# A graph network's aggregations: gathers and one-hot products replaced by dense products with a scattered graph matrix

## What was changed

The edges are no longer gathered per aggregation. Two dense matrices are made in HBM once: 6272 rows (sources) by 6272 columns (destinations) of float32, one with the weights and the self loops, one with edge counts. Each is laid out as 12 panels of 512 columns and one of 128; a partition's part of a panel is contiguous. The SP queue writes both full of zeros (the first with ones on its diagonal). GpSimd then scatters each of the 782 tiles into them with an indirect DMA that adds its 128 single float32 values to what is there. Tiles run in four streams, and in one stream each scatter waits for the one before; edges of a tile that fall on one place are summed first by a product on TensorE, and a destination that two streams share gets a column of its own, which is added later. The second matrix is cleared during the first aggregation and scattered during the next ones.

Each of the five aggregations is then, for every panel, 49 float32 products accumulated in one PSUM bank: the node table's block of 128 rows in SBUF as weights, the panel's 128x512 piece as the moving operand. Pieces of seven blocks (1.75 MB) come through a ring of four. The result is transposed (features by nodes); scaling, bias, ReLU and the layer's dense product follow per panel, beside the next panel's products. The attention is as before.

```diff
-            count_batches(passes[0], 0, table[0])
+            def load_panel(nth, i):
+                p = panel_order(nth)[i]
+                source = panel_of[COUNTS if nth == 4 else WEIGHTS][p]
+                for c, (lo, hi) in enumerate(pieces_of(p)):
+                    m = pieces_before(nth, i) + c
+                    if m >= RING:
+                        sp.wait_ge(pieces_used, m - RING + 1)
+                    sp.dma_start(ring[:, m % RING, 0:(hi - lo) * WIDTH[p]].rearrange("p (b c) -> p b c", c=WIDTH[p]),
+                                 source[:, lo:hi, 0:WIDTH[p]]).then_inc(landed[m % RING], 16)
+                    if nth == 0:
+                        zero_counts(p, lo, hi)
...
+            zero_weights()
...
+            for i in range(PANELS):
+                sp.wait_ge(built, needs[i])
+                load_panel(0, i)
...
+            def scatter(which, c, values):
...
+                for at in range(length):
+                    if which == WEIGHTS and at % TURN == 0:
+                        gp.wait_ge(placed, batches.index((c, at)) + 1)
+                    for q in range(streams):
...
+                        if done[q]:
+                            gp.wait_ge(stream_done[q], 16 * done[q])
+                        gp.indirect_dma_start(
+                            out=graph[which][:, :], out_offset=bass.IndirectOffsetOnAxis(ap=place[:, t:t + 1], axis=0),
+                            in_=values[:, t:t + 1], in_offset=None, compute_op=ALU.add).then_inc(stream_done[q], 16)
...
-            gathers(gp, 0, table[0], passes[0])
...
-            products(pe, passes[0], dense_stages(pe, gcn[1], [AGG], ["W1"], scaled(0)))
...
-            products(pe, passes[4], dense_stages(pe, sage_dense, [AGG, Y], ["Wl", "Wr"], scaled(2)))
+            stream(pe, 0, Y, beside_first)
+            stream(pe, 1, AGG, beside_second)
+            stream(pe, 2, Y, beside_third)
+            stream(pe, 3, AGG, beside_gin)
...
+            stream(pe, 4, Y, beside_sage)
...
+        def stream(pe, nth, source, beside):
+
+            for i, p in enumerate(panel_order(nth)):
+                w, bank = WIDTH[p], panel_bank(nth, i)
+                if nth * PANELS + i >= 2:
+                    pe.wait_ge(sums_read, nth * PANELS + i - 1)
+                for c, (lo, hi) in enumerate(pieces_of(p)):
+                    m = pieces_before(nth, i) + c
+                    pe.wait_ge(landed[m % RING], 16 * (m // RING + 1))
+                    for b in range(lo, hi):
+                        beside(pe, i, b)
+                        n = LAST if b == NB - 1 else P
+                        ins = pe.matmul(psum[:, bank, 0:w], source[0:n, b, :], ring[0:n, m % RING, (b - lo) * w:(b - lo + 1) * w],
+                                        start=(b == 0), stop=(b == NB - 1))
+                    ins.then_inc(pieces_used, 1)
```

More of the change, by code:

```diff
@@ L69, in build @@
     NGR = len(groups)
+    PANELS = NGR
+    EDGE_PANEL = PANELS - 1
+    ROWS_OF = P * NB
+    WIDTH = [BANK] * EDGE_PANEL + [P]
+    assert NB == EDGE_PANEL * GROUP + 1
+    PART = P
+    STREAMS = 4
+    TILES = [(c * P, P // STREAMS, STREAMS) for c in range(NT // P - 1)]
+    REST = NT - len(TILES) * P
+    TILES.append((len(TILES) * P, 8 * ceil_div(REST, 3 * 8), 3))
+    NCH = len(TILES)
+    STARTS = [first + q * length for first, length, streams in TILES for q in range(streams)]
+    PADS = len(STARTS) - 1
+    PAD = NP - PADS - 1
+    TURN = 8
+    NTP = ceil_div(NT, TURN) * TURN
+    TRASH = EDGE_PANEL * BANK + P
+    assert N <= PAD + 1 and STARTS[-1] < NT and TILES[-1][1] > P // 3
     ctx = ExitStack()
@@ L151, in build @@
         minus_row = hot[0:1, 2, :].bitcast(I32)
[L152 to L175, removed]
+        factors_t = hot[0:NB, 4:6, :]
+        row_buf = [hot[:, HOTS * k:HOTS * (k + 1), :].rearrange("p a b -> p (a b)") for k in range(2)]
         NX = 15872
@@ new lines, in build @@
+        assert parts_at + 5 * NTP // 2 <= 13960
+        batches = [(c, at) for c, (first, length, streams) in enumerate(TILES) for at in range(0, length, TURN)]
+        batch_groups = []
+        for b, (c, at) in enumerate(batches):
+            first, length, streams = TILES[c]
+            for q in range(streams):
+                for half in range(TURN // GROUP):
+                    batch_groups.append((b, q * TURN + half * GROUP, first + q * length + at + half * GROUP))
+        NG4 = len(batch_groups)
@@ L470, in build @@
[L470 to L480, removed]
-            return 16 * (nth * gathered_to(NSW) + gathered_to(b * BATCH + 1))
@@ new lines, in build, with scaled_no, chunk_counts @@
+        q_turned = sem("q_turned")
+        q_copied = sem("q_copied")
+        q_multiplied = sem("q_multiplied")
+        q_drained = sem("q_drained")
+        q_stored = sem("q_stored")
+        out_turned = sem("out_turned")
+        out_copied = sem("out_copied")
+        out_closed = sem("out_closed")
+        out_drained = sem("out_drained")
+        def scaled_no(nth, i):
+            return (nth if nth < 3 else 3) * PANELS + i + 1
+        def chunk_counts(which, c):
+            done = [0] * STREAMS
+            for first, length, streams in TILES[0:c]:
+                for q in range(streams):
+                    done[q] += min(length, NT - first - q * length)
+            return [which * sum(min(length, NT - first - q * length) for first, length, streams in TILES if q < streams) + done[q]
+                    for q in range(STREAMS)]
@@ new lines, in load_bounds, with before @@
+            def load_bounds():
+                def before(tile, n):
+                    return spread(dst_in[tile * P - 1:tile * P].rearrange("(a e) -> a e", a=1), 0, n)
+                for c, (first, length, streams) in enumerate(TILES):
+                    for q in range(streams):
+                        tile = first + q * length
+                        end = min(NTP, tile + length)
+                        if tile == 0:
+                            continue
+                        while tile < end:
+                            n = min(end, (tile // P + 1) * P) - tile
+                            sp.dma_start(bound_i[tile % P:tile % P + n, tile // P:tile // P + 1],
+                                         before(first + q * length, n)).then_inc(bounds_loaded, 16)
+                            tile += n
@@ new lines, in load_lists @@
+            def load_lists():
+                flat_row = dst_in.rearrange("(a e) -> a e", a=1)
+                for s in range(1, len(STARTS)):
+                    sp.dma_start(lists[:, L_BOUND + s - 1:L_BOUND + s], flat_row[:, STARTS[s] * P - 1:STARTS[s] * P]
+                                 ).then_inc(lists_loaded, 16)
+                for c, (first, length, streams) in enumerate(TILES):
+                    end = TILES[c + 1][0] * P if c + 1 < NCH else E
+                    sp.dma_start(lists[:, L_LAST + c:L_LAST + c + 1], flat_row[:, end - 1:end]).then_inc(lists_loaded, 16)
+                    sp.dma_start(lists[:, L_FIRST + c:L_FIRST + c + 1], flat_row[:, first * P:first * P + 1]).then_inc(lists_loaded, 16)
@@ new lines, in beside_sage, with panel_blocks, gcn_close @@
+        def beside_sage(pe, i, b):
+            if i == 0 and b % GROUP == 0:
+                pe.wait_ge(norm_sage.normed, norm_sage.before + b // GROUP + 1)
+            if i >= 1 and b == CLOSE_AT:
+                sage_turn(pe, i - 1)
+            if i >= 1 and b == LATE_AT:
+                sage_close(pe, i - 1)
+        def panel_blocks(nth, i):
+            return groups[panel_order(nth)[i]]
+        def gcn_close(pe, nth, i, name):
+            lo, hi = panel_blocks(nth, i)
+            e = nth * PANELS + i
+            pe.wait_ge(cut, e + 1)
+            if e >= 2:
+                pe.wait_ge(drained, e - 1)
+            for j in range(hi - lo):
+                ins = pe.matmul(psum[:, 2 + e % 2, j * P:(j + 1) * P], OT[:, (lo + j) * P:(lo + j + 1) * P], weights[:, WI[name], :],
+                                start=True, stop=True)
+            ins.then_inc(closed, 1)
@@ new lines, in gin_close @@
+        def gin_close(pe, i):
+            lo, hi = panel_blocks(3, i)
+            pe.wait_ge(hid_cut, i + 1)
+            pe.wait_ge(drained, 3 * PANELS)
+            if i >= 2:
+                pe.wait_ge(norm_att.var, norm_att.before + i - 1)
+            for j in range(hi - lo):
+                ins = pe.matmul(psum[:, 2 + i % 2, j * P:(j + 1) * P], hid_t[:, i % 2, j * P:(j + 1) * P], weights[:, WI["G2"], :],
+                                start=True, stop=True)
+            ins.then_inc(gin_closed, 1)
@@ new lines, in queries_turn, with queries @@
+        def queries_turn(pe, i):
+            lo, hi = panel_blocks(3, i)
+            pe.wait_ge(norm_att.normed, norm_att.before + i + 1)
+            if i >= 1:
+                pe.wait_ge(q_copied, i)
+            for j in range(hi - lo):
+                ins = pe.transpose(psum[:, 5, j * P:(j + 1) * P], Y[:, lo + j, :], ident[:, :])
```

(76 more changed lines are left out.)

1369 lines of the change are left out of this document (783 added, 586 removed).

## What the kernel has to compute

```
norm = dis[src] * ew * dis[dst]                       # self loops added, dis = 1/sqrt(weighted in-degree)
for W, b in ((W0, b0), (W1, b1), (W2, b2)):           # L0: three aggregations
    z = relu(segment_sum((z @ W)[src] * norm[:, None], dst) + b)
h = relu((x + segment_sum(ew[:, None] * x[src], dst)) @ W1 + b1) @ W2 + b2      # L1: one
# L2: attention over edges (q[src], q[dst], k of each edge; segment softmax over dst)
agg = segment_sum(x[src], dst) / max(count, 1)        # L3: one
out = agg @ W_l.T + b_l + x @ W_r.T;  out / max(norm(out), 1e-12)
# before each layer: h = relu(layernorm(x)); after it: x = x + layer(h)
```

## Where the time went without the edit

| | before |
|---|---|
| time, median of 3 (lowest to highest) | 6436.26 us (6434.48 to 6439.06) |
| span of the profiled execution | 8140.7 us |
| PE busy in the profiled span | 4013.1 us, 49% |
| PE weight loads | 2876.9 us, 35% |
| DVE busy | 3159.9 us, 39% |
| POOL busy | 4645.3 us, 57% |
| ACT busy | 1065.4 us, 13% |
| HBM read, written | 434.53 MB, 27.81 MB |

### Its profile

One profiled execution on the slowest core, in us unless ns is written; L12 is line 12 of the kernel. 1 busy time (PEld: TensorE's weight loads), 2 busy tenths in 40 slices (PEclk: granted clock), 3 DMA queues, 4 the chain that ended last, 5 costly groups with the idle time before them and its releaser, 6 DMA issues.

```text
span 8140.7 us, 111111 instructions
## 1 busy us (share of the span) xinstructions
PE 4013.1 (49%) x19975; PEld 2876.9 (35%) x20158; DVE 3159.9 (39%) x8280; ACT 1065.4 (13%) x2896; POOL 4645.3 (57%) x4696
## 2 busy tenths in 40 slices
PE   2344444344444444344334444578888873444445
PEld 1233333233333333233223333445555552333234
DVE  7222223222222222223422322368888875222223
ACT  1000000000000000000100000056666662000001
POOL 7655556555555555555555555456666644555553
PEclk7565566666565656666655665689999996666566
DMA  2111111211111111111111111145555541111111
GB/s 71 52 42 42 41 43 45 54 42 42 42 42 41 53 42 42 41 42 41 52 42 42 42 42 42 37 111 127 128 127 127 127 102 37 42 42 42 43 41 42
DMA packets 409748, 467.51 MB, mean 57 GB/s; under 512 B 116192, under 2 KB 317122, under 8 KB 409074
## 3 DMA queue, kind: packets, MB, share of 16 engines
q0 software_dynamic: 149008, 306.61, 14.8%
q1 hardware_dynamic: 215124, 132.51, 6.5%
q10 hardware_dynamic: 44958, 21.26, 1.0%
HBM read 434.53 MB, written 27.81 MB: 57 GB/s over the span
## 4 chain that ended last, share of the span: by engine, by line
issue 31%; ACTq 29%; SPq 17%; PE 16%; DVE 5%; another core or an unknown queue 2%; ACT 1%; DMA 1%; POOL 0%; DVEq 0%
ACTq L510 22%; SPq L510 14%; ACTq L503 4%; PE psum L1125 3%; PE psum L1090 3%; ACTq L574 3%; PE psum L1101 2%; PE psum L1083 2%; SPq L503 2%; PE psum L1012 1%; PE psum L1076 1%; PE psum L1068 1%; PE psum L1047 1%; SPq L627 1%
## 5 line engine op out<-in xcount | busy, mean ns | idle before, releaser
L870 POOL DMA_INDIRECT pool<-table,src_col x3800 | 3641.5, 958 | 2656.6 <-ACTq L603 1427.2
L1047 PE MATMUL psum<-pool 128*128 x8300 | 1933.5, 406 | 3447.1 <-SPq L627 1710.9
L1047 PEld LDWEIGHTS psum<-pool 128*128 128x128 f32 x8300 | 1696.5, 298 | 3933.2 <-issue 3921.8
L1828 DVE TENSOR_TENSOR work<-work,psum 128x1024 f32 x520 | 634.7, 1221 | 4432.4 <-PE psum L1053 1720.2
L1838 DVE TENSOR_SCALAR pool<-iota_f,rel_col,ew_col 128x128 f32<-128x128 f32 x3320 | 896.0, 358 | 10.0 <-DMA table<-work 3.9
L842 POOL DMA_INDIRECT gath<-table,src_col x520 | 520.7, 1001 | 348.7 <-PE psum L1076 222.2
L1037 PE MATMUL psum<-zero_rows,iota_b 128*128 128x512 bf16 x1029 | 487.7, 571 | 26.8 <-DVE work L1828 22.0
L1053 PE MATMUL psum<-zero_rows,iota_b 128*128 128x512 bf16 x868 | 445.5, 593 | 33.5 <-issue 32.2
L842 POOL DMA_INDIRECT ew_col<-table,src_col x312 | 299.2, 959 | 161.0 <-issue 79.9
L1308 ACT ACTIVATE pool<-psum 128x512 f32<-128x512 f32 (+1 forms) x104 | 55.5, 562 | 2526.9 <-issue 2444.6
L1090 PE MATMUL psum<-pool,weights 128*128 128x512 f32 x416 | 231.4, 638 | 249.0 <-issue 249.0
(11 more groups left out here) (247 smaller groups left out, 3826.7 us busy)
## 6 DMA issues: line engine op xcount, KB each, us to landing
pool<-table SPq DMA_DIRECT2D x7040, 0.5 KB
pool<-table ACTq DMA_DIRECT2D x7040, 0.5 KB
pool<-table,src_col POOLq DMA_INDIRECT x3800
pool<-edge_attr SPq DMA_DIRECT2D x832, 64.0 KB
pool<-step_masks SPq DMA_DIRECT2D x624, 48.0 KB
pool<-rel_rows SPq DMA_DIRECT2D x208, 128.0 KB
table<-work ACTq DMA_DIRECT2D x48, 256.0 KB
gath<-table,src_col POOLq DMA_INDIRECT x520
```

Source lines behind the costliest of these rows:

```text
L870: gp.indirect_dma_start(out=gath_ring[:, i % RING, :], out_offset=None, in_=source[:, :], in_offset=bass.IndirectOffsetOnAxis(ap=src_col[: ...
L1047: pe.matmul(window_sums(w)[:, bass.ds(places[s % REGS], 1), :].rearrange("p a d -> p (a d)"), hot_ring[:, s % HOT_RING, :], all_slots[:, b ...
L1828: v.tensor_tensor(into, into, window_sums(a), ALU.add).then_inc(steps.added, 1)
```

## Measured

The edit saved 14.1% of the run time.

The changed kernel takes 5525.01 us (median of 4, 5521.91 to 5539.72), the kernel before 6437.66 us beside it: a ratio of 0.8587 with a 95% interval of 0.8575 to 0.8599, 913 us less. Its profiled execution has a span of 5523.6 us.

A forecast was written before the change was run, and what follows sets the result against it. Five gather-paced aggregations were taken to bound the kernel before. Forecast: 1,550 us to the first aggregation's end, three aggregations 1,920, attention and joins 1,650, last aggregation and tail 670, sum 5,790 us, range 5,200 to 6,700 us.

The forecast's parts named there:

- three terms: After the first aggregation: next three aggregations 1,920 us; attention and its joins 1,650 us; last aggregation and its tail 670 us.
- one was too short: Start, build and first aggregation of the changed kernel: forecast to end near 1,550 us.
- That TensorE limits the stream: Streamed aggregation: TensorE, some 640 us with narrow panel and dense products, was taken as the limit.
- the small margin: Streamed aggregation: TensorE's some 640 us against transfers of 157 MB, extrapolated to 240 GB/s or 650 us.
- The extrapolation from the small transfers of the attention: Streamed transfers: 116 GB/s at a DMA share of 0.48 was extrapolated to 240 GB/s, 650 us per aggregation.
- A product's price: Float32 product with 512 columns, two records: 1.02 us to the next work; 588 per aggregation, 600 us.
- the last stage: End of the changed kernel: the last aggregation and its tail, forecast at 670 us.
- The attention: Attention and its joins, after the fourth aggregation: forecast at 1,650 us.
- The step that failed: Kernel before: nearly all of the profiler's 1,704 us falls on the gathers, so an unprofiled aggregation is about 880 us.
- The scatters: Build of the matrix: 782 scatters at the gathers' unprofiled pace of about 1.15 us, 900 us, beginning near 150 us.
- The prediction's strongest counter-case: Scatters at 2 us per tile add 660 us; transfers at 200 GB/s add 600 us more: about 7,050 us.
- The end of the first aggregation: About eight panels run before the last scatter; the rest and the second matrix's competing zeros end it near 1,550 us.

## Afterwards

### Why the prediction was right

Forecast were 5,790 us (range 5,200 to 6,700) and a faster kernel; measured are 5,525 us against 6,438 us. The main cause is as forecast. Each of the five aggregations of the kernel before was paced by GpSimd's gathers and was worth 952 us (the kernel before without one of them took 5480.9 us, not 6433.3 us), as its 760 gathers at 1.26 us give. In the changed kernel they are float32 products streamed at TensorE's pace: 527 us from the second aggregation to the third, 521 us from the third to the fourth, and with all joins 2,189 us for the four behind the first, where four gathered ones took 3,808 us. The price is the build of the matrices, with which the first aggregation ends only at 2,060 us. But that the sum came within 5% is in part luck: three terms were too long by 777 us together, and one was too short by 510 us.

- **That TensorE limits the stream: right, by more than the small margin it was given.** With three of seven blocks loaded, the distance between aggregations stayed at 526.6 us; with 28 of 49 products it fell to 391.5 us, at 405 to 409 GB/s. The extrapolation from the small transfers of the attention, 116 GB/s at a busy share of 0.48 to 240 GB/s, was far too low.
- **A product's price: 1.02 us forecast, 0.858 us measured.** The figure was the distance to the next work of another kind, in a stretch in which TensorE changes between kinds of products. In an unbroken row of 49 products at full clock a panel takes 42.06 us. With 588 such products in an aggregation this is 95 us, 286 us over three aggregations, as large as the 284 us that this term was too long, and most of the 117 us of the last stage.
- **The attention: 1,650 us forecast, 1,274 us measured.** The profiled execution of the kernel before took 1,704 us longer than the unprofiled ones. The step that failed is the one that put nearly all of this on the gathers and none on the attention. Half of the attention's rounds is worth 549 us unprofiled in the kernel before and 546 us in the changed one; the profiled loop of 1,336 us was a lengthened one. By the same step an aggregation of the kernel before was taken as 880 us, not 952 us.
- **The scatters: 1.15 us each forecast, 2.14 us measured.** They were priced as gathers, and the gathers too low: these come every 1.26 us at best. An adding scatter keeps GpSimd for 1.55 us, not 0.96 us, and with 0.30 us to the next makes 1.85 us; without the add the instruction took 0.96 us and the kernel 5155.4 us. The remaining 0.29 us are for the most part waits for landings (197 us in all, beyond the usual 0.30 us each). The prediction's strongest counter-case had 2 us per tile, and that part of it came true; its reason, each stream waiting for its own round trip, was mostly not the cause. With each scatter waiting for all before it, one took 3.59 us in a quiet stretch and 6.5 us beside the zeros, and four streams hide up to 7.4 us.
- **The end of the first aggregation: 1,550 us forecast, 2,060 us measured.** Forecast were the last scatter near 1,050 us (150 + 900) and then 500 us for the panels left and the competing zeros of the second matrix. Measured are 1,786 us and 274 us. So the scatters' price is the whole miss and more, and the stretch behind them, given too long, took 226 us of it back. That the zeros compete was foreseen; what their place costs was not asked. With these zeros written earlier, one transfer at a time, the aggregation ended at 1902.5 us and the kernel took 5359.1 us; with no second matrix at all it took 5359.9 us. So their place cost 166 us, 3% of the kernel.
- **The second build has no slack, which the prediction didn't say.** Its last scatter starts at 3,707 us, just behind the end of the fourth aggregation at 3,696 us; in the changed kernel this costs some 4 us. But when products were left out, the aggregations shortened and the kernel got 300 us slower, since scatters beside full transfers slowed to 2.69 us each on average and the attention's gathers wait behind them on the same engine.

### What to carry to other kernels

Price an instruction from a row of its own kind and surroundings: a back-to-back product from a back-to-back row, an adding scatter not from a gather; and don't assign the extra of a lengthened profile to one stage without a run that leaves another stage out. When a bulk write can go anywhere, put it into the stretch in which the transfer queues have room, with one transfer in flight if small transfers run beside it: here that was worth 166 us, against 136 us with three in flight. Before speeding up the engine that limits, look at what ends together with it: here the scatters of a second engine did, and a shorter aggregation made the kernel longer.

### What the runs showed of the hardware

- An indirect DMA of 128 single float32 values takes GpSimd 1.55 us with an add and 0.96 us without it, in the same kernel at the same place; 0.30 us to the next in both.
- Such an adding scatter into HBM, when each waits for the one before, takes 3.59 us from issue to issue in a quiet stretch and 6.5 us beside zeros at 291 GB/s (4.27 us on average over the build). With four in flight, single ones stand in the chain from issue to landing at 9.6 to 12 us beside zeros and loads, and at 17.5 us beside loads at 413 GB/s.
- A share of 0.97 of the DMA engines at 307 GB/s did not mean that they were at their limit: with fewer products in the way the same transfers went at 405 to 409 GB/s, and with fewer bytes the time did not change.
- TensorE's granted clock was 1.00, the 2.4 GHz level, through the aggregations in which it worked without a break, and stayed at 0.98 to 1.00 with 28 of 49 products (busy 82 to 84%); in the gathered aggregations of the kernel before it was 0.61 on average, between the levels of 1.2 and 2.4 GHz, with TensorE busy 45%. In the build, from 540 to 1,100 us with TensorE busy 17 to 19%, it was 0.59 to 0.60.
